# Mixture-of-experts output with w2 stationary and one PSUM bank per batch, token weights put on the first layer by DMA

## The chip, the cores and the metric

One Trainium2 chip, all 8 cores, each working on two of the sixteen batch elements, with no exchange between cores. The time is device microseconds of the slowest core, median of several runs. [...]

## What is computed

One transformer layer on `x` of shape (16, 512, 128): layer norm, an attention with 16 heads of 8, LoRA-added projections and a linear bias by position, and a residual; then layer norm, a mixture of 8 experts, and a residual. The change touches only the mixture:

```python
logits = xf @ gate_w + gate_b                       # (tokens, 8)
probs = softmax(logits); gates, expert_idx = top_k(probs, 2)
h = relu(einsum('nc,ech->neh', xf, w1) + b1)        # hidden, 256 per expert
expert_out = einsum('neh,ehc->nec', h, w2) + b2
weights = einsum('nk,nke->ne', gates, one_hot(expert_idx))
out = einsum('ne,nec->nc', weights, expert_out)
```

All experts are computed for all tokens; six of a token's eight weights are zero.

## The kernel before, in words

Everything is float32; the large products of attention scores and of the experts' first layer run in the one-pass form (fp32r), the first layer split in three products of high and low parts. The rest are plain float32 matmuls, which the profile shows as two records each. The instruction streams are written out by hand for each engine, with semaphores; nothing is reordered.

**Attention** runs in 32 steps (batch, group of 4 heads, quarter of 128 queries), as a software pipeline of 39 slots. In slot t TensorE makes the scores of step t for their maxima (`score`, L520, read by VectorE's `reduce_max`, L845), the turned scores of step t-6 (`score_t`, L536, read by ScalarE's exp, L737), and `weigh` (L552) of step t-7. Slots 32 to 38 have no scores of the first kind any more. Small jobs that share PSUM bank 7 (`pass_small`) are placed in slots by `small_in_slot`, and after attention by `SMALL_AFTER_HIDDEN` and `SMALL_AFTER_OUT`; each waits until the job before it in the list `SMALL` has been read out of the bank, so their order is fixed. Batch 0 of a core ends its attention at slot 29, so its residual, its second layer norm (`token_scales`, `normalise`, L818 to L834, on VectorE), its turned activations (`x2_0`, slot 34, L428), the split into high and low part (`split_x`) and its gate logits (`gate0`, slot 35) are made in the slots of batch 1.

**Experts.** There are 16 units of work, n = 8 b + e. `hidden(n)` (L578 to L580) makes two chunks of 128 hidden units by 512 tokens in PSUM, three matmuls of 512 columns each. ScalarE adds b1 and takes the relu (L800) into the buffers of `probs`, a ring of 8 chunks. `expert_out(n)` (L652) uses the hidden chunk as stationary operand: for each quarter of the tokens and each chunk, 128 by 128 weights loaded from `h` and 128 columns of w2 streamed, eight matmuls (16 records). VectorE adds the result, times the token's weight, to the sum (`add_expert`, L923, four instructions per expert). Three PSUM banks are used in turn. `expert_out` runs two units behind `hidden`. The hidden chunks of units 0 and 1 are made early, in slots 36 and 37 (`EARLY_IN_SLOT`), with VectorE's `early_relu` (L880).

The token weights come from `gate_logits`, ScalarE's `exp_logits` and `gate_weights` (L898 to L910, ranks by comparison). For batch 0 these run at slots 36 and 37; before the change nobody but `add_expert` and `wT0` waits for them. `wT0` and `wT1` (L477, four transposes; copied to SBUF by `copy_weights_turned`, L688, with the expert on the partition: 8 rows of 512) are used only for b2's share, four small matmuls (`b2_0`, `b2_1`, L433) and one addition (`add_b2`, L932).

Batch 1's ctx, attn, out, x2 and gate jobs run between the experts of batch 0.

**Queues.** All loads but five go out on SP's queue (L288 to L301), then SP moves rows of the projections between partitions (`place_group`, L321; const_rows, L308, 32 partitions to 32 partitions) and the maxima (L332). At the end SP waits for `y_added` and stores each batch (L343). POOL builds `own` (L377), per-head copies of K, used by `score` and `score_t`.

Of the kernel before, what the change touches and what calls it, by code (L numbers as in the profile page):

```python
# [27 lines left out]
P = 128  # L28
# [7 lines left out]
E = 8  # L36
# [53 lines left out]
SMALL_AFTER_HIDDEN = {2: "ctx1_0", 7: "gate1"}  # L90
SMALL_AFTER_OUT = {2: "ctx1_1", 3: "attn1", 4: "out1", 5: "wT0", 6: "x2_1", 7: "b2_0", 10: "wT1", 12: "b2_1"}
SMALL = [n for t in range(-1, SLOTS) for n in small_in_slot(t)] + \
        [d[n] for n in range(EXPERTS) for d in (SMALL_AFTER_HIDDEN, SMALL_AFTER_OUT) if n in d]
# [26 lines left out]
def layer(nc, d, out):  # L120
    with ExitStack() as ctx:
# [58 lines left out]
        b1 = sb("b1", [P, E * FC])  # L180
        b2 = sb("b2", [E, C])
        wT = [sb(f"wT{b}", [E, S]) for b in range(B)]
# [13 lines left out]
        early_h = w1[:, :, :].rearrange("p e f -> p (e f)")  # L196
        h = lambda m: early_h[:, m * S:(m + 1) * S] if m < EARLY else probs[:, (m - EARLY) % H_RING // J, (m - EARLY) % J, :]
# [37 lines left out]
        hidden_ready, early_h_ready, h_ready = sem("hidden_ready"), sem("early_h_ready"), sem("h_ready")  # L235
        y_ready, y_added = sem("y_ready"), sem("y_added")
        stored = sem("stored")

# [27 lines left out]
        def chunk_bias(m):  # L266
            return b1[:, m % (E * FC):m % (E * FC) + 1]

        def h_made(eng, m):

            if m < EARLY:
                eng.wait_ge(early_h_ready, m + 1)
            else:
                eng.wait_ge(h_ready, m - EARLY + 1)

        def hidden_bank(m):
            return PS[:, B_BANK + m % B_RING if m < EARLY else m % H_BANKS, :]
# [9 lines left out]
        def _(sp):  # L287
# [11 lines left out]
            sp.dma_start(b1[:, :], d["b1T"]).then_inc(b_in, 16)  # L299
            sp.dma_start(b2[:, :], d["b2"]).then_inc(b_in, 16)  # L300
# [47 lines left out]
        def _(pool):  # L348
# [37 lines left out]

            def place_v(b):
# [19 lines left out]
            for k in range(ACT_OWN + 1, GROUPS):  # L407
                build_own(k)
                if k == G:
                    split_w1()  # L410
                if k == G + 1:
                    for b in range(B):
                        residual(b)
# [3 lines left out]
        def _(pe):  # L417
# [19 lines left out]
            def pass_small(name):  # L437
                kind, _, rest = name.partition("_")
                b = int(name[-1]) if kind in ("x2", "b2") else int(kind[-1])
# [33 lines left out]
                elif kind.startswith("wT"):  # L473
                    fill(name)
                    pe.wait_ge(weight_ready, b + 1)
                    for q in range(QT):
                        last = pe.transpose(small[0:E, q * P:(q + 1) * P], weight[b][:, q, :], ident[:, :])  # L477
                elif kind == "b2":

                    fill(name)  # L480
                    last = tokens_times(wT[b], b2[:, :], P)
                else:
                    fill(name)
                    pe.wait_ge(gate_in, 16 * 2)
                    last = tokens_times(xnT[b], gate_w[:, :], E)
# [70 lines left out]
            def hidden(n):  # L556
# [6 lines left out]
                for c in range(FC):  # L563
                    m = FC * n + c
                    bank = hidden_bank(m)
                    if m < B_RING:

                        pe.wait_ge(probs_ready, LATE_B)
                    elif m < EARLY:
                        h_made(pe, m - B_RING)  # L570
                    elif m < EARLY + H_BANKS:

                        pe.wait_ge(probs_ready, J * STEPS)
                    else:

                        h_made(pe, m - H_BANKS)
# [25 lines left out]
            for t in range(SLOTS):  # L602
# [32 lines left out]
                if t in EARLY_IN_SLOT:  # L635
                    hidden(EARLY_IN_SLOT[t])


            def expert_out(n):
                e = n % E  # L640
                bank = PS[:, Y_BANK + n % Y_RING, :]
                h_made(pe, FC * (n + 1) - 1)
                if n == 0:
                    pe.wait_ge(w2_in, 16)

                    h_made(pe, EARLY - 1)
                if n >= Y_RING:

                    pe.wait_ge(y_added, n - Y_RING + 1)
                for q in range(QT):  # L650
                    for c in range(FC):
                        last = pe.matmul(bank[:, q * C:(q + 1) * C], h(FC * n + c)[:, q * P:(q + 1) * P], w2[:, FC * e + c, :],  # L652
                                         start=c == 0, stop=c == FC - 1)
                last.then_inc(y_ready, 1)

            for n in range(Y_LAG, EXPERTS + Y_LAG):
# [4 lines left out]
                expert_out(n - Y_LAG)  # L661
# [5 lines left out]
        def _(act):  # L667
# [90 lines left out]
            for t in range(SLOTS):  # L758
# [22 lines left out]
                if t == 37:  # L781
                    exp_logits(0)
            copy_ctx(B * PAIRS - 1)

            act.wait_ge(b_in, 16 * 2)
            for n in range(Y_LAG, EXPERTS):
                if n == 4:
                    copy_small("attn1", attnT)
                if n == 6:
                    copy_weights_turned(0)  # L790
                if n == 7:
                    copy_small("x2_1", xnT[1][:, :])
                if n == 11:
                    copy_weights_turned(1)
                for m in range(FC * n, FC * (n + 1)):
                    act.wait_ge(hidden_ready, m + 1)
                    if m - EARLY >= H_RING:

                        act.wait_ge(y_ready, n - H_RING // FC + 1)
                    act.activation(h(m), hidden_bank(m), ACT.Relu, bias=chunk_bias(m)).then_inc(h_ready, 1)  # L800
                if n == 7:
                    exp_logits(1)
# [3 lines left out]
        def _(dve):  # L806
# [69 lines left out]
            def early_relu(n):  # L876
                for m in range(FC * n, FC * (n + 1)):
                    dve.wait_ge(hidden_ready, m + 1)
                    dve.wait_ge(b_in, 16 * 2)
                    dve.tensor_scalar(h(m), hidden_bank(m), chunk_bias(m), 0.0, ALU.add, ALU.max).then_inc(early_h_ready, 1)  # L880
# [31 lines left out]

            def add_expert(n):
                b, e = n // E, n % E
                dve.wait_ge(y_ready, n + 1)
                if e == 0:
                    dve.wait_ge(weight_ready, b + 1)
                else:

                    dve.wait_ge(y_added, n)  # L920
                before = acc[b] if e else X1[b]
                for q in range(QT):
                    last = dve.scalar_tensor_tensor(out=acc[b][:, q, :], in0=PS[:, Y_BANK + n % Y_RING, q * C:(q + 1) * C],  # L923
                                                    scalar=weight[b][:, q, e:e + 1], in1=before[:, q, :],
                                                    op0=ALU.mult, op1=ALU.add)
                last.then_inc(y_added, 1)

            def add_b2(b, n):

                dve.wait_ge(small_filled, small_before(f"b2_{b}") + 1)  # L930
                dve.wait_ge(y_added, n + 1)
                dve.tensor_tensor(acc[b][:, :, :], small.rearrange("p (q c) -> p q c", q=QT), acc[b][:, :, :], ALU.add)\  # L932
                   .then_inc(small_emptied, 1)
                dve.wait_ge(small_emptied, small_before(f"b2_{b}") + 1)
# [49 lines left out]
            for t in range(SLOTS):  # L984
# [12 lines left out]
                if t < STEPS:  # L997
                    take_max(t, 1)
                if t == 32:
# [7 lines left out]
                if t in EARLY_IN_SLOT:  # L1007
                    early_relu(EARLY_IN_SLOT[t])
# [3 lines left out]
            for n in range(Y_LAG, EXPERTS + Y_LAG):  # L1012
                if n == 2:
                    scale_ctx(1, 0)
                if n == 7:
# [5 lines left out]
                if n == 13:  # L1021
                    add_b2(1, n - Y_LAG - 1)
                add_expert(n - Y_LAG)
                if n == 2:
                    scale_ctx(1, 1)
# [79 lines left out]
```

## Time and profile before

| | |
|---|---|
| Time, median of 3 runs | 203.43 us (203.07 to 203.68) |
| Span of the profiled execution, core 2 (longest) | 201.7 us |
| Spans of the eight cores | 197.2 to 201.7 us |
| TensorE matmul, busy (profile page) | 184.8 us, 92% of the span |
| TensorE weight loads, busy | 116.9 us, 58% |
| VectorE, busy | 131.8 us, 65% |
| ScalarE, busy | 115.1 us, 57% |
| GpSimd, busy | 54.3 us, 27% |
| Chain that ended last | PE 82%, DVE 7%, DMA 4%, ACT 2% |
| DMA moved | 8.18 MB, mean 41 GB/s |

The span runs from the first to the last instruction of a core; the measured time also holds what lies around it, and the execution profiled is not one of those timed. The page shows the core of 201.5 us; the rows further down are those of core 2. PE is TensorE's matmuls, PEld its weight loads, DVE VectorE, ACT ScalarE, POOL GpSimd, SPq the issue of DMAs on SP. Matmuls are pipelined: a record's own length (0.39 to 0.6 us) is longer than the time it holds the engine back, which the chain of waits shows.

### The profile page before, as it was taken

The page shows a single profiled execution, that of the slowest core. Times are in us where ns is not written, and L with a number is a line of the kernel's source. Part 1 is how long each engine was busy: PE and PEld are TensorE (multiplying, and loading weights), DVE is VectorE, ACT ScalarE, POOL GpSimd, SP SyncE. Part 2 cuts the span into 40 slices and gives each one's busy share as a digit, 9 for nine tenths or more (in the row PEclk, how much of TensorE's full clock was granted, in tenths as well). Part 3 has the DMA queues.
Part 4 walks back from the last instruction along what each step waited for, and adds up shares of the span by engine and source line. Part 5 has one row for each costly group of instructions (what it writes and reads, how often), then busy time and mean ns, then how long its engine had stood idle before and what let it go on. Part 6 is the DMA issues. An engine that isn't in the chain of part 4 may idle for free.

```text
span 201.5 us, 2849 instructions; the slowest of 8 cores (197.2 to 201.7 us)
## 1 busy us (share of the span) xinstructions
PE 184.8 (92%) x1012; PEld 116.9 (58%) x1012; DVE 131.8 (65%) x301; ACT 115.1 (57%) x204; POOL 54.3 (27%) x41
## 2 busy tenths in 40 slices
PE   0389998699999999999999999899999999999992
PEld 0362655344544445454555453345799998988991
DVE  0963489978787687877778875733855869243343
ACT  3141758677667686676856668885344443453320
POOL 8000164283899998438000000000000000000000
PEclk9999999999999999999999999999999999999998
DMA  4879514231203002000000000000000000100001
GB/s 122 189 209 268 123 39 106 52 98 46 61 0 79 2 20 65 0 7 0 3 0 0 8 0 2 3 3 0 2 0 3 0 0 3 52 0 0 5 0 52
DMA packets 8224, 8.18 MB, mean 41 GB/s; under 512 B 1865, under 2 KB 6161, under 8 KB 8082
## 3 DMA queue, kind: packets, MB, share of 16 engines
q1 hardware_dynamic: 7696, 7.40, 14.2%
q10 hardware_dynamic: 514, 0.60, 1.1%
q8 instruction: 8, 0.13, 0.3%
q14 instruction: 6, 0.05, 0.1%
HBM read 3.67 MB, written 0.52 MB: 21 GB/s over the span
## 4 chain that ended last, share of the span: by engine, by line
PE 82%; DVE 7%; DMA 4%; ACT 2%; issue 2%; SPq 1%; DVEq 0%
PE PS L536 16%; PE PS L652 14%; PE PS L552 14%; PE PS L520 13%; PE PS L578 4%; PE PS L580 4%; PE PS L579 4%; DVE rowmax L845 4%; PE PS L433 3%; DMA LB<-in_BT 3%; PE PS L509 2%; PE PS L492 2%; PE PS L428 2%; PE PS L590 1%; ACT probs L737 1%
## 5 line engine op out<-in xcount | busy, mean ns | idle before, releaser
L845 DVE TENSOR_REDUCE rowmax<-PS 128x2 f32<-128x1024 f32 x64 | 76.0, 1219 | 20.2 <-PE PS L520 20.2
L737 ACT ACTIVATE probs<-PS 128x512 f32<-128x512 f32 x128 | 70.9, 596 | 28.9 <-PE PS L536 27.0
L536 PE MATMUL PS<-Qst,own 128*128 128x512 f32 x128 | 50.2, 435 | 1.4 <-ACT probs L737 0.7
L520 PE MATMUL PS<-own,Qst 128*128 128x512 f32 x128 | 44.0, 425 | 1.5 <-DVE rowmax L845 1.3
L536 PEld LDWEIGHTS PS<-Qst,own 128*128 128x128 f32 x128 | 22.0, 188 | 36.0 <-ACT probs L737 31.6
L377 POOL TENSOR_SCALAR own<-Kst,head_mask 128x512 fp32r<-128x512 f32 x20 | 31.0, 1567 | 15.9 <-PE PS L536 11.6
L552 PE MATMUL PS<-probs,V 128*32 128x512 f32 x256 | 34.1, 605 | 0.0
L800 ACT ACTIVATE probs<-PS,b 128x512 f32<-128x512 f32 x28 | 19.2, 688 | 21.3 <-PE PS L580 20.7
L520 PEld LDWEIGHTS PS<-own,Qst 128*128 128x128 f32 x128 | 24.2, 194 | 11.5 <-DVE rowmax L845 4.2
L923 DVE SCALAR_TENSOR_TENSOR x_in<-PS,weight,x_in 128x128 f32<-128x128 f32 x56 | 15.9, 346 | 20.1 <-PE PS L652 19.9
L652 PEld LDWEIGHTS PS<-w,probs 128*128 128x128 f32 x224 | 26.8, 192 | 1.0
L652 PE MATMUL PS<-w,probs 128*128 128x128 f32 x224 | 27.0, 275 | 0.0
L578 PE MATMUL PS<-whole_hi,w_hi 128*128 128x512 f32 x32 | 13.8, 433 | 0.0
L580 PE MATMUL PS<-whole_hi,w_lo 128*128 128x512 f32 x32 | 12.7, 397 | 0.0
L579 PE MATMUL PS<-whole_lo,w_hi 128*128 128x512 f32 x32 | 12.6, 395 | 0.0
L398 POOL TENSOR_TENSOR whole_lo<-full,whole_hi 128x512 fp32r<-128x512 f32 x4 | 5.1, 1274 | 24.2 <-ACT whole_hi L704 24.2
L552 PEld LDWEIGHTS PS<-probs,V 128*32 128x32 f32 x256 | 5.0, 108 | 9.6 <-issue 8.2
L585 PE MATMUL PS<-LB,LA 8*128 8x128 f32 x8 | 2.1, 436 | 8.3 <-DMA LB<-in_BT 8.3
L578 PEld LDWEIGHTS PS<-whole_hi,w_hi 128*128 128x128 f32 x32 | 6.0, 189 | 1.8 <-issue 0.8
L580 PEld LDWEIGHTS PS<-whole_hi,w_lo 128*128 128x128 f32 x32 | 6.0, 188 | 1.4
L585 PEld LDWEIGHTS PS<-LB,LA 8*128 8x128 f32 x8 | 1.8, 323 | 8.3 <-DMA LB<-in_BT 8.3
L579 PEld LDWEIGHTS PS<-whole_lo,w_hi 128*128 128x128 f32 x32 | 6.1, 191 | 0.8
(97 smaller groups left out, 152.5 us busy)
## 6 DMA issues: line engine op xcount, KB each, us to landing
w<-in_w SPq DMA_DIRECT2D x1, 1024.0 KB, 11.1
Kst<-whole_hi SPq DMA_DIRECT2D x14, 64.0 KB, 2.0
Qst<-whole_hi SPq DMA_DIRECT2D x14, 64.0 KB, 2.0
x_in<-in_x SPq DMA_DIRECT2D x2, 256.0 KB, 4.0
full<-in_consts ACTq DMA_DIRECT2D x1, 512.0 KB, 7.9
out<-x_in SPq DMA_DIRECT2D x2, 256.0 KB, 2.3
Kst<-whole_lo SPq DMA_DIRECT2D x7, 64.0 KB, 2.0
Qst<-whole_lo SPq DMA_DIRECT2D x7, 64.0 KB, 2.0
```

Of the source, the lines that this page charges most:

```text
L377: pool.tensor_scalar(own_k(k, j), Kst[b][:, g, :].bitcast(F32), head_mask[:, j:j + 1], None, ALU.mult)\
L520: pe.matmul(PS[:, j, :], Qst[b][:, g, q * P:(q + 1) * P], own_k(t // QT, j), start=True, stop=True)\
L536: pe.matmul(st_bank(n), own_k(w // QT, i)[:, q * P:(q + 1) * P], Qst[b][:, g, :], start=True, stop=True).then_inc(st_ready, 1)
L552: last = pe.matmul(ctx_bank[32 * j:32 * j + 32, :], values[:, at:at + 32], probs[:, w % PROBS_RING, j, :], start=first, stop=last_one)
L578: pe.matmul(bank, w1_hi[:, e, cols], x_hi[b], start=True, stop=False)
L579: pe.matmul(bank, w1_hi[:, e, cols], x_lo[b], start=False, stop=False)
L580: pe.matmul(bank, w1_lo[:, e, cols], x_hi[b], start=False, stop=True).then_inc(hidden_ready, 1)
L652: last = pe.matmul(bank[:, q * C:(q + 1) * C], h(FC * n + c)[:, q * P:(q + 1) * P], w2[:, FC * e + c, :], start=c == 0, stop=c == FC - 1)
L737: act.activation(probs[:, w % PROBS_RING, i, :], st_bank(n), ACT.Exp)\
L800: act.activation(h(m), hidden_bank(m), ACT.Relu, bias=chunk_bias(m)).then_inc(h_ready, 1)
L845: dve.reduce_max(rowmax[k % 2][:, 2 * p:2 * p + 2, q], PS[:, 2 * p:2 * p + 2, :], AX_X).then_inc(max_taken, 1)
L923: last = dve.scalar_tensor_tensor(out=acc[b][:, q, :], in0=PS[:, Y_BANK + n % Y_RING, q * C:(q + 1) * C], scalar=weight[b][:, q, e:e + 1], ...
```

## The change

What it does:

- w2 becomes the stationary operand of `expert_out`: two float32 matmuls of 512 token columns per expert, one per chunk, and all experts of a batch add up in one PSUM bank (bank 4 for batch 0, bank 5 for batch 1). The sum is therefore turned (channel on the partition): after the last expert of a batch ScalarE copies it to SBUF, TensorE turns it with four transposes (`y0`, `y1`) and VectorE adds the residual (`finish`).
- The token weight is multiplied onto the hidden chunk. Since relu(x + b) w = max(x, -b) w + b w for w not negative, VectorE makes each chunk with one instruction (`weighted_hidden`: max with -b1, times the token weight), two per expert; ScalarE's relu and VectorE's `add_expert` are gone.
- The token weights must lie on all 128 partitions for that. For each expert SP issues a DMA that reads row e of `wT` (one partition, 2 KB) 128 times and writes it to a 128 by 512 tile, 256 KB, in the buffers of `own`: 8 DMAs for each batch, a semaphore each.
- b1's share is joined with b2: `b2p`, sixteen small matmuls in slot 31 (8 columns of `b1_apart` stationary, 128 columns of w2 streamed), gives b1 times w2 for each expert; VectorE adds b2 (`all_b2`), and one matmul per batch (`b2_all` stationary, 512 columns of `wT`) opens the bank's sum. `add_b2` is gone. `b1_apart` (64 KB) is one more load on SP, and POOL negates b1.
- The early hidden chunks in slots 36 and 37 are gone. `wT0` moves to slot 38; batch 1's small jobs move up, `wT1` from after unit 10 to after `hidden(7)`.

The diff, cut to its core:

```diff
-EARLY_IN_SLOT = {36: 0, 37: 1}
-EARLY = FC * len(EARLY_IN_SLOT)
-Y_BANK, Y_RING = 4, 3
+Y_BANK = 4
...
-             29: ["out0"], 34: ["x2_0"], 35: ["gate0"]}.get(t, [])
+             29: ["out0"], 31: ["b2p"], 34: ["x2_0"], 35: ["gate0"], 38: ["wT0"]}.get(t, [])
...
-SMALL_AFTER_HIDDEN = {2: "ctx1_0", 7: "gate1"}
-SMALL_AFTER_OUT = {2: "ctx1_1", 3: "attn1", 4: "out1", 5: "wT0", 6: "x2_1", 7: "b2_0", 10: "wT1", 12: "b2_1"}
+SMALL_AFTER_HIDDEN = {0: "ctx1_0", 1: "ctx1_1", 2: "attn1", 3: "out1", 5: "x2_1", 6: "gate1", 7: "wT1"}
+SMALL_AFTER_OUT = {E + Y_LAG - 1: "y0", EXPERTS + Y_LAG - 1: "y1"}
...
+        def token_weights(b, e):
+
+            n = E * b + e
+            return own[:, n // J, n % J, :].bitcast(F32)
...
+            sp.dma_start(b1_apart[:, :, :], d["b1_apart"].rearrange("p (m e) -> p m e", e=E)).then_inc(b_in, 16)
...
             for b in range(B):
 
-                sp.wait_ge(y_added, E * (b + 1))
+                sp.wait_ge(small_emptied, small_before(f"wT{b}") + 1)
+                sp.wait_ge(st_ready, J * STEPS)
+                for e in range(E):
+                    sp.dma_start(token_weights(b, e), wT[b][e:e + 1, :].unsqueeze(1).to_broadcast([1, P, S])).then_inc(spread_in[b][e], 16)
+            for b in range(B):
+
+                sp.wait_ge(small_emptied, small_before(f"y{b}") + 1)
                 sp.dma_start(out[b].rearrange("(q p) c -> p q c", p=P), acc[b][:, :, :]).then_inc(stored, 16)
...
-                elif kind == "b2":
+                elif name == "b2p":
 
                     fill(name)
-                    last = tokens_times(wT[b], b2[:, :], P)
+                    pe.wait_ge(b_in, 16 * 3)
+                    pe.wait_ge(w2_in, 16)
+                    for m in range(E * FC):
+                        last = pe.matmul(small[0:E, 0:C], b1_apart[:, m, :], w2[:, m, :], start=m == 0, stop=m == E * FC - 1)
+                elif kind in ("y0", "y1"):
+
+                    fill(name)
+                    pe.wait_ge(y_copied, b + 1)
+                    for q in range(QT):
+                        last = pe.transpose(small[:, q * P:(q + 1) * P], xnT[b][:, q * P:(q + 1) * P], ident[:, :])
...
             def expert_out(n):
-                e = n % E
-                bank = PS[:, Y_BANK + n % Y_RING, :]
-                h_made(pe, FC * (n + 1) - 1)
+                b, e = n // E, n % E
+                bank = y_bank(b)
...
-                if n >= Y_RING:
-
-                    pe.wait_ge(y_added, n - Y_RING + 1)
-                for q in range(QT):
-                    for c in range(FC):
-                        last = pe.matmul(bank[:, q * C:(q + 1) * C], h(FC * n + c)[:, q * P:(q + 1) * P], w2[:, FC * e + c, :],
-                                         start=c == 0, stop=c == FC - 1)
+                    pe.wait_ge(probs_ready, J * STEPS)
+                if e == 0:
+
+                    pe.wait_ge(small_emptied, small_before(f"wT{b}") + 1)
+                    pe.wait_ge(small_emptied, small_before("b2p") + 1)
+                    pe.matmul(bank, b2_all[:, :], wT[b][:, :], start=True, stop=False)
+                pe.wait_ge(h_ready, FC * (n + 1))
+                for c in range(FC):
+                    last = pe.matmul(bank, w2[:, FC * e + c, :], h(FC * n + c), start=False, stop=e == E - 1 and c == FC - 1)
...
-            for n in range(Y_LAG, EXPERTS + Y_LAG):
+            for n in range(EXPERTS + Y_LAG):
                 if n < EXPERTS:
                     hidden(n)
                 if n in SMALL_AFTER_HIDDEN:
                     pass_small(SMALL_AFTER_HIDDEN[n])
-                expert_out(n - Y_LAG)
+                if n >= Y_LAG:
+                    expert_out(n - Y_LAG)
...
+                if t == 38:
+                    copy_weights_turned(0)
...
-                    act.activation(h(m), hidden_bank(m), ACT.Relu, bias=chunk_bias(m)).then_inc(h_ready, 1)
...
+            def copy_y(b):
+                act.wait_ge(y_ready, E * (b + 1))
+                act.activation(xnT[b][:, :], y_bank(b), ACT.Copy).then_inc(y_copied, 1)
...
+            def weighted_hidden(n):
+
+                b, e = n // E, n % E
                 for m in range(FC * n, FC * (n + 1)):
                     dve.wait_ge(hidden_ready, m + 1)
...
+                    dve.wait_ge(spread_in[b][e], 16)
+                    if m >= H_RING:
+
+                        dve.wait_ge(y_ready, n - H_RING // FC + 1)
+                    dve.scalar_tensor_tensor(out=h(m), in0=hidden_bank(m), scalar=minus_b1[:, m % (E * FC):m % (E * FC) + 1],
+                                             in1=token_weights(b, e), op0=ALU.max, op1=ALU.mult).then_inc(h_ready, 1)
+
+            def all_b2():
+
+                dve.wait_ge(small_filled, small_before("b2p") + 1)
+                dve.wait_ge(b_in, 16 * 3)
+                dve.tensor_tensor(b2_all[:, :], small[0:E, 0:C], b2[:, :], ALU.add).then_inc(small_emptied, 1)
+
+            def finish(b):
+
+                dve.wait_ge(small_filled, small_before(f"y{b}") + 1)
+                dve.tensor_tensor(acc[b][:, :, :], small.rearrange("p (q c) -> p q c", q=QT), X1[b][:, :, :], ALU.add)\
+                   .then_inc(small_emptied, 1)
...
-            for n in range(Y_LAG, EXPERTS + Y_LAG):
-                if n == 2:
-                    scale_ctx(1, 0)
-                if n == 7:
-                    split_x(1)
-                    gate_logits(1)
-                if n == 8:
-                    add_b2(0, n - Y_LAG - 1)
-                    gate_weights(1)
...
+            for n in range(EXPERTS):
+                if n in (0, 1):
+                    scale_ctx(1, n)
                 if n == 4:
                     add_out(1)
                     token_scales(X1[1:2])
                     normalise(X1[1], xn[1], 0)
+                if n == 6:
+                    split_x(1)
+                if n == 7:
+                    gate_logits(1)
+                    gate_weights(1)
+                weighted_hidden(n)
+                if n == E + 1:
+                    finish(0)
+            finish(1)
```

## Rows read from the trace of the kernel before

**Rows 1.** Windows of the experts' stage, core 2, with the column heads.

```profile
core 2: us, PE busy (x) PEld busy (x) DVE busy (x) ACT busy (x) POOL busy (x), PEclk, DMA share, GB/s
142.40:161.00 18.60, 18.60 (x138) 17.12 (x135) 12.83 (x63) 8.61 (x13) 0.00 (x0) 1.00 0.00 1
...
176.00:192.30 16.30, 16.30 (x112) 14.62 (x112) 6.42 (x21) 6.62 (x10) 0.00 (x0) 1.00 0.03 9
```

**Rows 2.** Chain that ended last, 140 to 202 us: start, length, what.

```profile
189.24 1.78 PE PS L652 x16
191.02 0.23 PE PS L578
...
192.43 5.37 PE PS L652 x48
...
198.43 0.52 DVE x_in L923 x2
```

**Rows 3.** The same chain, 120 to 142 us.

```profile
122.98 0.44 PE PS L536
...
125.17 0.28 DVE nm_lo L849
...
129.47 1.12 DVE xn L834 x4
...
130.73 0.63 PE PS L428 x4
```

**Rows 4.** Timeline of slots 36 to 38 and the gate weights: start, length, engine, line.

```profile
136.54 0.60 ACT L737 ACTIVATE probs<-PS 128x512 f32<-128x512 f32 x1 [0.32 <-PE PS L536]
...
138.17 1.57 ACT L737 ACTIVATE probs<-PS 128x512 f32<-128x512 f32 x3 [1.03 <-PE PS L536]
...
140.56 0.22 ACT L749 ACTIVATE gates<-logits 128x32 f32<-128x32 f32 x1
...
141.37 1.06 PE L552 MATMUL PS<-probs,V 128*32 128x512 f32 x8
142.14 0.18 DVE L898 TENSOR_REDUCE tiny<-gates 128x4 f32<-128x32 f32 x1
...
144.59 0.19 DVE L910 SCALAR_TENSOR_TENSOR weight<-rank,gates 128x32 f32<-128x32 f32 x1
```

**Rows 5.** Groups of instructions by form: busy us, mean ns, idle before.

```profile
L932 DVE TENSOR_TENSOR x_in<-PS,x_in 128x512 f32<-128x512 f32 x2 | 1.4, 692 | 0.2
...
L688 ACT ACTIVATE wT<-PS 8x512 f32<-8x512 f32 x2 | 1.2, 587 | 3.1 <-PE PS L477 3.1
...
L969 DVE SCALAR_TENSOR_TENSOR Kst<-PS,stack_bias,lo_rows_hi 128x512 fp32r<-128x512 f32 x1 | 0.8, 751 | 4.0 <-ACT lo_rows_hi L696 4.0
```

**Rows 6.** Chain that ended last, 26 to 46 us, early in attention.

```profile
29.20 0.86 PE PS L509 x2
30.06 0.89 PE PS L433 x8
...
39.81 0.43 PE PS L520
...
42.96 0.24 PE PS L520
```

**Rows 7.** DMA issues: kind, count, KB each, median us from issue to landing.

```profile
out<-x_in SPq DMA_DIRECT2D x2, 256.0 KB, 2.3
...
Qst<-const_rows SPq DMA_DIRECT2D x1, 256.0 KB, 7.1
```

**Rows 8.** Windows: weight loads; const_rows transfers; a stretch after waits. Columns as above.

```profile
12.75:13.75 1.00, 0.65 (x4) 0.25 (x2) 0.96 (x6) 1.00 (x1) 0.00 (x0) 1.00 1.08 369
21.00:22.00 1.00, 1.00 (x4) 0.48 (x3) 0.82 (x2) 1.00 (x2) 0.00 (x0) 1.00 1.27 217
36.30:39.70 3.40, 2.66 (x8) 1.70 (x9) 2.95 (x3) 1.29 (x3) 0.08 (x1) 0.80 0.27 68
```

**Rows 9.** Timeline of SP's queue: start, length of the issue.

```profile
125.48 0.63 SPq L332 DMA_DIRECT2D Qst<-nm_hi  x1
```

More of the change, by code:

```diff
@@ L86, in small_in_slot @@
     return names
-SMALL_AFTER_HIDDEN = {2: "ctx1_0", 7: "gate1"}
-SMALL_AFTER_OUT = {2: "ctx1_1", 3: "attn1", 4: "out1", 5: "wT0", 6: "x2_1", 7: "b2_0", 10: "wT1", 12: "b2_1"}
+SMALL_AFTER_HIDDEN = {0: "ctx1_0", 1: "ctx1_1", 2: "attn1", 3: "out1", 5: "x2_1", 6: "gate1", 7: "wT1"}
+SMALL_AFTER_OUT = {E + Y_LAG - 1: "y0", EXPERTS + Y_LAG - 1: "y1"}
 SMALL = [n for t in range(-1, SLOTS) for n in small_in_slot(t)] + \
-        [d[n] for n in range(EXPERTS) for d in (SMALL_AFTER_HIDDEN, SMALL_AFTER_OUT) if n in d]
+        [d[n] for n in range(EXPERTS + Y_LAG) for d in (SMALL_AFTER_HIDDEN, SMALL_AFTER_OUT) if n in d]
 def small_before(name):
@@ L180, in layer @@
         b1 = sb("b1", [P, E * FC])
+        minus_b1 = sb("minus_b1", [P, E * FC])
+        b1_apart = sb("b1_apart", [P, E * FC, E])
         b2 = sb("b2", [E, C])
+        b2_all = sb("b2_all", [E, C])
         wT = [sb(f"wT{b}", [E, S]) for b in range(B)]
@@ L234, in layer @@
         logits_ready, exps_ready, weight_ready = sem("logits_ready"), sem("exps_ready"), sem("weight_ready")
-        hidden_ready, early_h_ready, h_ready = sem("hidden_ready"), sem("early_h_ready"), sem("h_ready")
-        y_ready, y_added = sem("y_ready"), sem("y_added")
+        hidden_ready, h_ready = sem("hidden_ready"), sem("h_ready")
+        minus_b1_ready = sem("minus_b1_ready")
+        spread_in = [[sem(f"spread{b}_{e}_in") for e in range(E)] for b in range(B)]
+        y_ready, y_copied = sem("y_ready"), sem("y_copied")
         stored = sem("stored")
+        def token_weights(b, e):
+            n = E * b + e
+            return own[:, n // J, n % J, :].bitcast(F32)
         def v_copy(b):
@@ L264, in slot_of_step, with y_bank @@
             return t // BSTEPS, t // QT % G, t % QT
[L266 to L274, printed above, removed]
         def hidden_bank(m):
[L277 removed]
+            return PS[:, m % H_BANKS, :]
+        def y_bank(b):
+            return PS[:, Y_BANK + b, :]
         def st_bank(n):
@@ L438, in pass_small @@
                 kind, _, rest = name.partition("_")
-                b = int(name[-1]) if kind in ("x2", "b2") else int(kind[-1])
+                b = 0 if name == "b2p" else int(name[-1]) if kind == "x2" else int(kind[-1])
                 if kind.startswith("xn"):
@@ L782, in _ @@
                     exp_logits(0)
+                if t == 38:
+                    copy_weights_turned(0)
             copy_ctx(B * PAIRS - 1)
[L785 to L790, printed above, removed]
-                if n == 7:
[L792 to L799, printed above, removed]
-                    act.activation(h(m), hidden_bank(m), ACT.Relu, bias=chunk_bias(m)).then_inc(h_ready, 1)
-                if n == 7:
-                    exp_logits(1)
+            def copy_y(b):
+                act.wait_ge(y_ready, E * (b + 1))
+                act.activation(xnT[b][:, :], y_bank(b), ACT.Copy).then_inc(y_copied, 1)
+            copy_small("attn1", attnT)
+            copy_small("x2_1", xnT[1][:, :])
+            exp_logits(1)
+            copy_weights_turned(1)
+            for b in range(B):
+                copy_y(b)
         @block.vector
@@ L911, in gate_weights @@
                                          in1=p, op0=ALU.is_lt, op1=ALU.mult).then_inc(weight_ready, 1)
[L913 to L934, printed above, removed]
             def biases():
@@ L998, in _ @@
                     take_max(t, 1)
+                if t == 31:
+                    all_b2()
                 if t == 32:
@@ L1087 @@
     arrays["b1T"] = ffn("b1").reshape(E * FC, P).T
+    apart = np.zeros((P, E, FC, E), ffn("b1").dtype)
+    for e in range(E):
+        apart[:, e, :, e] = ffn("b1")[e].reshape(FC, P).T
+    arrays["b1_apart"] = apart.reshape(P, E * FC * E)
     arrays["w2"] = ffn("w2")
```

32 lines of the change are left out of this document (10 added, 22 removed).

## The prediction, made blind

> **What bounds the kernel now.** I read the windows of the experts' stage first: TensorE is busy for the whole of both, its weight loads for 17.12 of 18.60 us and 14.62 of 16.30, VectorE and ScalarE for 39 to 69 and 41 to 46%, and the DMA engines are idle (1 to 9 GB/s) [rows 1]. Then the chain of waits: from the end of attention to the last 1.1 us it is TensorE without a gap, per expert six matmuls of 0.23 us (1.4) and `expert_out` at 1.78 [rows 2]. At the end three `expert_out` run alone (5.37 us to 197.80), VectorE adds 1.15 us more, and the store ends the span at 201.7 [rows 2]. So a microsecond taken from TensorE here is a microsecond won, and anything that TensorE must wait for is one lost. Ahead of that, slots 31 to 35 hang on another chain: the last score, the last maximum (`nm_lo` at 125.17), the layer norm of batch 0, done at 130.59, and `x2_0` right behind it [rows 3]. In slots 36 and 37 ScalarE waits for TensorE, 1.03 us before the three exps at 138.17, because the early hidden chunks stand in between [rows 4].
>
> **The parts, on the clock of this execution.**
>
> *w2 stationary.* Eight products of 128 columns take 1.78 us. The new form is two float32 products of 512 columns; the chain has one at full clock, two records in 0.86 us [rows 6], so 1.72. The same columns are streamed, only 64 records instead of 256: 16 x 0.06 = 1.0 us won. VectorE's new instruction has the form of L969, 0.75 us, 1.5 per expert [rows 5] against TensorE's 3.1, and the relu that leaves ScalarE and the additions that leave VectorE lay beside TensorE: nothing. The two b2 products: 0.86 each for about 1.1 now, 0.4 won.
>
> *`b2p` in slot 31.* Sixteen products are 32 records of 128 columns; eight such took 0.89 [rows 6]: 3.55 us. It stands between the last scores and `max7`, so it pushes the chain of [rows 3]; ScalarE has two exps left by then, so nothing covers it. Between 0 (if it slid into waits further on) and 3.9, I take 3.5.
>
> *No early hidden.* The exps run on: 136.54 + 0.60 + 1.57 + 0.60 = 139.3, `weigh` starts at 139.4, not 141.37 [rows 4], 2.0 won; the twelve matmuls come back behind attention, 2.8 lost.
>
> *The token weights become a condition.* Today `gate_weights` is covered by hidden chunks. Now: exp of the logits at 139.55 (0.22 long), VectorE 2.64 us (142.14 to 144.78 today), so 142.25; `wT0` 0.64 and its copy 0.59 [rows 4, 5]: 143.5, plus 3.5 from `b2p`: SP issues the first spread at 147.0. TensorE stands in `wT0` for 1.8 us; behind it there are two hidden units and two ctx jobs, and the third unit needs a bank that `weighted_hidden(0)` empties. VectorE stands in its wait for the spread, with `scale_ctx`, batch 1's layer norm and its gates queued behind it. On SP only the two stores stand behind the spreads. `all_b2` makes VectorE wait in slot 31; behind it is `negmax_rest`, which needs the later `max7` anyway.
>
> *The spread itself* is the disputed price: 256 KB, read 128 times from one partition. No row shows a transfer that narrow at its source. From below: 256 KB at the best rate seen, 369 GB/s onto 128 partitions [rows 8], 0.7 us, with the issue (0.63 [rows 9]) as the pace; a store of that size lands 2.3 us after issue [rows 7]. From above: const_rows goes from 32 partitions to 32, and while these four transfers drain (with the last of w2 among them) the engines are all busy yet move 217 GB/s [rows 8], and 256 KB land after 7.1 us [rows 7]; shared evenly that is 6.8 GB/s per partition, 38.6 us per spread. The row shows that narrow ends cost. What shape does the cost have? A quarter of the partitions gives 0.59 of the rate, not a quarter: partitions are served in lanes, and 32 of them sit on about half of the sixteen. Eight lanes at 217 are 27.1 GB/s each, close to one engine's share of 369, 23.1. One source partition sits on one lane: 262144 B / 27.1 = 9.7 us per spread, and the eight of a batch follow one another. I take 9.7, as const_rows is the nearest row: SBUF at both ends, and narrow. The writing end, 128 partitions, is wide; that the narrow reading end counts alike is the step I can't show.
>
> [...]
>
> **The sum, forecast.** 9.7 us per expert is three times TensorE's 3.1, so the stage is paced by DMA. First issue 147.0; fixed part of a landing 1.6 (2.3 less 0.7); 16 x 9.7 = 155.2: the last spread lands at 303.8. Batch 1's eight follow without a gap: `wT1` hangs on VectorE's seventh unit, about 4 us of gates after it, and SP issues about when batch 0's eighth transfer is through (225). Then two chunks 1.5, last `expert_out` 1.72 + 0.2, copy 0.6, `y1` 0.64, addition 0.7 [rows 5]: 309.2. TensorE then works 3.1 us in 9.7. After waits of TensorE the trace has a stretch at a mean granted clock of 0.80 [rows 8] in which matmuls take 0.43 for 0.24 later [rows 6], the 1.2 GHz level; at that level the tail costs 2.2 more: 311.4. Store 2.7 as today: span 314.1. The median stands 1.7 above the profiled span of 201.7, so **316 us**. `b1_apart`'s load (one more issue ahead of const_rows) and POOL's negation cost nothing: build and `place_group` of group 1 come later; without that cover, 0.6.
>
> **Rivals.**
>
> *The spread is hidden* (reading one partition 128 times costs no more than a wide read; anything up to 3.1 us per expert). For it: the write end is wide, and each engine reads the same 2 KB again. Against: const_rows. Then TensorE still bounds: `b2p` +3.5, slots -2.0 and +2.8, `wT0` +1.8, first landing +0.5, `wT1` (gates 4.2 us behind 3.1 of cover and a bit) +1.3, `y0` waiting for its copy, and its transposes +1.3, `expert_out` -1.0, b2 -0.4, tail (copy, transposes, addition for four additions) +1.1: +8.9, **212 us**.
>
> *Dearer source.* At 6.8 GB/s per partition 28.9 us more for each of 16: about 780 us. Or two lanes side by side (rows 0 to 3 and 4 to 7): 4.85 us, about 238.
>
> *Faster than before.* TensorE's weight loads are busy 92% of the stage [rows 1]; if the 1.78 us were set by them and not by the columns, a record of 512 columns at 0.23, as the one-pass form has, makes `expert_out` 0.94: 13.4 won instead of 1.0. With a hidden spread 200 us. The point that decides is 0.29 us per record, and spreads under 3.1. The L509 pair at 0.43 per record [rows 6] speaks against it.
>
> **How the numbers follow.** 9.7 per spread 0.66; hidden 0.20; between them 0.03; dearer 0.07; records cheap 0.03; the last 0.01 for cancellations near zero. A measurement tells 0.3% (0.6 us) from no change. Every case but the cheap records is slower: slower 0.95, same 0.02, faster 0.03. The forecast's own range is 312 (`b2p` at nothing) to 330 (lanes at 25.1 GB/s, halfway between 23.1 and 27.1: 10.4 us, 11.9 more, and the upper `b2p`). That holds about 0.65, so the range reaches down to the hidden case: **210 to 330**, which leaves out the dearer and the faster one.
>
> **What would show it.** Right: a new DMA landing about 10 us behind its predecessor, DMA engines busy through the whole stage at some 27 GB/s, `weighted_hidden` waiting 8 us for it sixteen times, TensorE's clock down in between, 3.5 us of `b2p` ahead of `max7`. Wrong: spreads that land every 0.7 to 3 us; then TensorE is dense again, with gaps at `wT0`, `wT1` and `y0` alone. Records of `expert_out` under 0.3 us apart would mean the third rival.

## The result, and the profile after

314.47 us (314.07 to 315.05) stand against 203.56 us for the kernel before, measured beside it: a ratio of 1.544 [1.539, 1.549], half as long again. The profiled execution has a span of 312.0 us on core 5, the longest (the eight lie between 308.7 and 312.0), so the median stands 2.5 us above it. The forecast was 316 us. One execution of experiment 6, 271.3 us, is left out below: cores 0 to 3 showed a lower granted clock of TensorE in it (0.82 to 0.87 of full speed) than cores 4 to 7 (0.91 to 0.93).

A spread is one of the sixteen 256 KB transfers of token weights; it lands when its semaphore reports it complete.

The page of that core, cut to four rows of slices (7.8 us each), one group and one kind of transfer:

```profile
PE   0799799999999999996246573930496435775463
...
PEclk9999989999999999999859767765597897657755
DMA  6792232021000000000899989988489999998831
GB/s 147 195 243 63 69 87 54 2 53 38 14 4 3 0 4 1 2 3 0 28 27 28 27 33 32 28 26 27 22 26 27 27 27 37 27 27 26 35 39 35
...
L898 DVE SCALAR_TENSOR_TENSOR probs<-PS,minus_b,own 128x512 f32<-128x512 f32 x32 | 22.6, 746 | 119.1 <-issue 76.3
...
own<-wT SPq DMA_DIRECT2D x16, 256.0 KB, 31.3
```

Up to the nineteenth slice the page looks much as before. From the twentieth on the DMA engines are mostly eight or nine tenths busy and move some 27 GB/s, TensorE is mostly busy for 3 to 7 tenths where it was dense [rows 1], and its granted clock, as the mean of a slice, mostly lies between 0.5 and 0.8 of full speed; from 266 to 270 us it is 0.50. VectorE's new instruction takes 0.746 us, and VectorE stands idle for 119.1 us in front of it.

VectorE's timeline in the experts' stage, `weighted_hidden` alone (two instructions a line; in brackets the wait before them):

```profile
159.41 1.41 DVE L898 SCALAR_TENSOR_TENSOR probs<-PS,minus_b,own 128x512 f32<-128x512 f32 x2 [10.03 <-DMA own<-wT]
169.19 1.41 DVE L898 SCALAR_TENSOR_TENSOR probs<-PS,minus_b,own 128x512 f32<-128x512 f32 x2 [7.65 <-DMA own<-wT]
179.01 1.41 DVE L898 SCALAR_TENSOR_TENSOR probs<-PS,minus_b,own 128x512 f32<-128x512 f32 x2 [8.42 <-DMA own<-wT]
188.03 1.41 DVE L898 SCALAR_TENSOR_TENSOR probs<-PS,minus_b,own 128x512 f32<-128x512 f32 x2 [7.60 <-DMA own<-wT]
...
217.36 1.41 DVE L898 SCALAR_TENSOR_TENSOR probs<-PS,minus_b,own 128x512 f32<-128x512 f32 x2 [7.31 <-DMA own<-wT]
224.04 1.41 DVE L898 SCALAR_TENSOR_TENSOR probs<-PS,minus_b,own 128x512 f32<-128x512 f32 x2 [1.79 <-DMA own<-wT]
236.04 1.41 DVE L898 SCALAR_TENSOR_TENSOR probs<-PS,minus_b,own 128x512 f32<-128x512 f32 x2 [10.58 <-issue]
...
300.92 1.41 DVE L898 SCALAR_TENSOR_TENSOR probs<-PS,minus_b,own 128x512 f32<-128x512 f32 x2 [5.47 <-issue]
```

The starts are 9.8 us apart, against TensorE's 3.1 per expert [rows 2]. Two places differ: from row 2 to row 3 of `wT`'s eight it is 9.0, and the last of each batch comes 6.7 to 6.9 us after its predecessor. Between the batches there are 12.0 us.

The chain that ended last, at `b2p`, at the first issues of either batch, and at the end:

```profile
123.65 3.59 PE PS L497 x32
...
146.05 0.61 PE PS L490 x4
...
147.30 0.56 SPq L346
...
147.90 0.58 SPq L346
...
148.53 6.82 SPq L346
...
155.38 9.74 SPq L346
...
224.06 0.47 SPq L346
...
302.38 3.79 PE PS L668 x4
...
306.20 0.61 ACT xnT L805
...
306.94 1.10 PE PS L503 x4
...
308.06 0.69 DVE x_in L910
```

The chain shows `b2p` at its price, the first spread issued at 147.30 behind `wT0` and its copy, and SP standing in the issue itself from the third spread on, 9.7 us from the fourth. At the end `expert_out`, 1.72 us at full clock [rows 6], takes 3.79 at a granted clock of 0.50, and the four transposes 1.10.

### The profile page after: what moved, and what is told of

It reads as the page before. It is cut to its first block, busy times and chain, and to the rows that moved or that the text cites. A ratio compares the mean times of both kernels' runs of the same rounds, so it can differ in the third digit from the quotient of the medians.

```text
span 312.0 us, 2462 instructions; the slowest of 8 cores (308.7 to 312.0 us)
## 1 busy us (share of the span) xinstructions
PE 221.6 (71%) x848; PEld 116.1 (37%) x848; DVE 134.0 (43%) x266; ACT 97.0 (31%) x178; POOL 54.5 (17%) x42
## 4 chain that ended last, share of the span: by engine, by line
PE 36%; SPq 27%; DMA 22%; DVE 7%; issue 4%; ACT 3%; ACTq 1%; DVEq 0%
SPq L346 27%; DMA own<-wT 18%; PE PS L558 11%; PE PS L574 9%; PE PS L542 8%; DMA full<-in_consts 3%; DVE rowmax L855 2%; PE PS L514 1%; PE PS L668 1%; PE PS L497 1%; PE PS L446 1%; ACT probs L753 1%; PE PS L531 1%; PE PS L441 1%; ACT const_rows L696 1%
## 5 line engine op out<-in xcount | busy, mean ns | idle before, releaser
L898 DVE SCALAR_TENSOR_TENSOR probs<-PS,minus_b,own 128x512 f32<-128x512 f32 x32 | 22.6, 746 | 119.1 <-issue 76.3
L595 PE MATMUL PS<-whole_hi,w_hi 128*128 128x512 f32 x32 | 20.2, 631 | 48.2 <-DVE probs L898 48.2
L668 PE MATMUL PS<-probs,w 128*128 128x512 f32 x64 | 44.5, 834 | 7.3 <-DVE probs L898 7.3
L595 PEld LDWEIGHTS PS<-whole_hi,w_hi 128*128 128x128 f32 x32 | 8.6, 268 | 60.0 <-DVE probs L898 57.9
L668 PEld LDWEIGHTS PS<-probs,w 128*128 128x128 f32 x64 | 17.0, 279 | 26.6 <-issue 14.9
L805 ACT ACTIVATE xnT<-PS 128x512 f32<-128x512 f32 x2 | 1.2, 598 | 81.6 <-PE PS L668 81.6
L597 PE MATMUL PS<-whole_hi,w_lo 128*128 128x512 f32 x32 | 17.3, 542 | 0.0
L596 PE MATMUL PS<-whole_lo,w_hi 128*128 128x512 f32 x32 | 17.3, 540 | 0.0
L700 ACT ACTIVATE xnT<-PS 128x512 f32<-128x512 f32 x4 | 2.4, 589 | 31.6 <-PE PS L441 31.6
L597 PEld LDWEIGHTS PS<-whole_hi,w_lo 128*128 128x128 f32 x32 | 8.8, 276 | 2.4
L596 PEld LDWEIGHTS PS<-whole_lo,w_hi 128*128 128x128 f32 x32 | 8.8, 275 | 1.7 <-issue 0.5
## 6 DMA issues: line engine op xcount, KB each, us to landing
own<-wT SPq DMA_DIRECT2D x16, 256.0 KB, 31.3
out<-x_in SPq DMA_DIRECT2D x2, 256.0 KB, 12.1
```

Source lines behind the costliest of these rows:

```text
L595: pe.matmul(bank, w1_hi[:, e, cols], x_hi[b], start=True, stop=False)
L596: pe.matmul(bank, w1_hi[:, e, cols], x_lo[b], start=False, stop=False)
L597: pe.matmul(bank, w1_lo[:, e, cols], x_hi[b], start=False, stop=True).then_inc(hidden_ready, 1)
L668: last = pe.matmul(bank, w2[:, FC * e + c, :], h(FC * n + c), start=False, stop=e == E - 1 and c == FC - 1)
L898: dve.scalar_tensor_tensor(out=h(m), in0=hidden_bank(m), scalar=minus_b1[:, m % (E * FC):m % (E * FC) + 1], in1=token_weights(b, e), op0=A ...
```

## The experiments

Two theories stood against each other: the change is slow because of the narrow source of the spreads, or because of something else that came with it (the new order, the new operands, the 256 KB written 16 times). What a kernel changes of the computation is said once with its edit.

**1. The same transfers from 128 partitions.** All that is changed is what the spreads read; the weights on the first layer are then other numbers.

```diff
-  sp.dma_start(token_weights(b, e), wT[b][e:e + 1, :].unsqueeze(1).to_broadcast([1, P, S]))
+  sp.dma_start(token_weights(b, e), Qst[0][:, e % G, :].bitcast(F32))
```

> Every spread reads a tile of 128 partitions (rows of Qst, so the weights on the first layer are wrong numbers) instead of one row of wT; the count, size, writing end and issue of the 16 DMAs stay. If the narrow reading end is the price (one partition, one lane of 27 GB/s), a spread falls from 9.7 to about 1 us, TensorE bounds the stage again, and the time is the hidden case, 212 us (209 to 215). If the bytes or the writing end are the price, it stays at 314.

213.52 us, ratio 1.049 [1.044, 1.054]. The page of the slowest core, clock, transfers and their landing (5.3 us a slice):

```profile
PEclk9999999999999999999999999996999999999998
...
GB/s 116 198 200 240 142 81 58 86 69 78 0 53 25 6 75 0 6 0 5 0 3 3 0 2 3 5 0 16 380 2 0 3 0 376 72 0 3 0 0 51
...
own<-Qst SPq DMA_DIRECT2D x16, 256.0 KB, 2.6
```

The same bytes into the same buffers, by the same queue, land in 2.6 us instead of 31.3, nearly a whole batch in one slice at 376 to 380 GB/s, and the granted clock is back but for one slice. 101 of the 111 us lost go with the narrow source; some 10 are the rest of the change.

**2. The eight rows through HBM.** `wT` is stored to HBM (16 KB) and each spread reads its row there, 128 times; the kernel's output is what it was.

```diff
+  sp.dma_start(scratch[b], wT[b][:, :]).then_inc(bounced[b], 16)
+  sp.wait_ge(bounced[b], 16)
...
-  sp.dma_start(token_weights(b, e), wT[b][e:e + 1, :].unsqueeze(1).to_broadcast([1, P, S]))
+  sp.dma_start(token_weights(b, e), scratch[b, e:e + 1, :].broadcast_to([P, S]))
```

> wT of a batch (16 KB) is stored to HBM first, and the eight spreads read their 2 KB row there, 128 times each; all else as in the changed kernel. Narrow end in SBUF as the price: as e1 plus one store's landing of about 2.3 us ahead of the first spread, 214.5 us (212 to 218). If reading one row over and over is the price wherever it lies, it stays near 314.

221.54 us, ratio 1.088 [1.082, 1.093]: 7 us more than expected, yet 93 less than the change. So it is not that one row is read 128 times, but that it is read out of one partition of SBUF. Spans of two cores, and the landing:

```profile
core 0: 211.3 us, clock 0.992
core 1: 220.2 us, clock 0.969
```

```profile
own<-scratch SPq DMA_DIRECT2D x16, 256.0 KB, 6.7
```

The median landing on core 1 is 6.7 us, and the cores lie between 211.3 and 220.2. Core 1 issues its first spread 2.1 us later than core 0 and waits 5.24 us for it instead of 3.11; TensorE then works there at a granted clock of 0.50 to 0.58 from 155 to 165 us, where core 0 keeps 1.00, and the second batch is issued 9.2 us later.

**3 and 4. Two queues.** Half of a batch's spreads go out on ScalarE's queue: rows 4 to 7 in one kernel, the odd rows in the other.

```diff
-  for e in range(E):
+  for e in range(E // 2):            # the other: range(0, E, 2)
...
+  for e in range(E // 2, E):         # the other: range(1, E, 2)
+      act.dma_start(token_weights(b, e), wT[b][e:e + 1, :].unsqueeze(1).to_broadcast([1, P, S])).then_inc(spread_in[b][e], 16)
```

> Same DMAs, but rows 0 to 3 go out on SP's queue and rows 4 to 7 on ScalarE's, at the same time. If four neighbouring partitions share a lane, the two queues use two lanes: a batch's spreads take 4 x 9.7 = 39 us instead of 77, batch 1's begin at about 205, and the time is about 264 us (255 to 272). If all reading of SBUF by DMA has one limit, or each transfer one limit by order of issue, it stays at 314.

> As e3, but even rows on SP's queue and odd rows on ScalarE's, so that the two transfers in flight read neighbouring partitions. If the lane is shared by four partitions, nothing is won: 314 us (308 to 322). If every partition has a limit of its own, two run side by side and it is as e3, about 264.

283.27 us, ratio 1.392 [1.383, 1.400], with rows 0 to 3 against 4 to 7; 322.44 us, ratio 1.584 [1.574, 1.594], with even against odd, just above the range expected: its second batch is issued at 231.14 us, 7 later than in the changed kernel. The GB/s row of the page, first the one, then the other:

```profile
GB/s 133 215 268 123 62 92 60 1 57 9 52 5 0 4 0 5 1 2 4 0 19 38 46 43 55 54 37 6 2 0 27 38 52 48 53 58 53 10 0 39
```

```profile
GB/s 153 223 203 59 68 77 51 35 18 51 2 2 3 2 2 1 4 1 17 27 27 27 27 34 26 28 26 25 2 27 27 27 26 35 27 27 27 32 39 34
```

Two queues alone bring nothing: 27 GB/s. Two queues on rows from either side of partition 4 reach 53 to 58, which is twice 27. The 27 GB/s are therefore a limit neither of the queue, which moved 376 to 380 in experiment 1, nor of the engines. They belong to a group of source partitions, a lane, in which 0 to 3 lie together and 4 to 7 do too. The gain fell short of the 264 us expected. A batch takes 50 us from its first issue to its last landing where 39 had been reckoned, as its first four slices hold only 19 to 46 and 27 to 52 GB/s. Rows 4 to 7 also land before they are needed: row 3 of the second batch lands at 258.78 us, and the four units behind it follow at TensorE's pace.

**5. One queue, other order.** The rows are issued as 0, 4, 1, 5, 2, 6, 3, 7; nothing else changes.

```diff
-  for e in range(E):
+  for e in (0, 4, 1, 5, 2, 6, 3, 7):
```

> The changed kernel, source in wT again, one queue, but the spreads of a batch issued in the order 0, 4, 1, 5, 2, 6, 3, 7, so that neighbours in the queue read different groups of four partitions. Three transfers are in flight at a time. If the engines can be in different transfers, the two lanes overlap and the time falls to 265 to 300 us. If the engines go through the queue in step, or all reading has one limit, 314.

276.41 us, ratio 1.358 [1.350, 1.365]: the order of one loop is worth 38 us. The GB/s row reaches 53 to 58 as with two queues:

```profile
GB/s 136 184 247 122 95 63 68 61 1 59 5 57 2 2 4 0 5 0 1 5 1 12 27 44 57 55 53 47 11 2 9 28 42 58 53 54 57 46 0 39
```

**6. Rows four partitions apart, one queue.** A small transfer first moves the rows to partitions 0, 4, 8 ... 28 of a buffer that attention has done with; SBUF has no room left for one of their own.

```diff
+  sp.dma_start(Qst[0][0:4 * E:4, b, :].bitcast(F32), wT[b][:, :]).then_inc(moved[b], 16)
+  sp.wait_ge(moved[b], 16)
...
-  sp.dma_start(token_weights(b, e), wT[b][e:e + 1, :].unsqueeze(1).to_broadcast([1, P, S]))
+  sp.dma_start(token_weights(b, e), Qst[0][4 * e:4 * e + 1, b, :].bitcast(F32).unsqueeze(1).to_broadcast([1, P, S]))
```

> The changed kernel, but the eight rows of each batch's turned weights are first moved by one small transfer (16 KB) to partitions 0, 4, 8 ... 28 of a buffer that attention has done with, and the spreads read them from there; one queue, in the old order. My theory (a source partition is served by one lane of about 27 GB/s, four neighbouring partitions share one, and a queue has about three transfers under way): up to three lanes at once, some 80 GB/s in the GB/s row, three landings per 9.7 us, which is TensorE's 3.1 us per expert; with a landing of 9.7 us ahead of each batch, 220 to 232 us. Rival A (one transfer after another, wherever the rows lie: one queue is the bound): 27 GB/s and some 316 us. Rival B (no more than two transfers overlap, whichever lanes): 54 GB/s and about 270 us.

259.6 us, a single execution, so without an interval. My figure, 220 to 232, falls. Rival B holds in its rate, 54 GB/s; its time was 10 us too long. Windows, columns as in [rows 1]:

```profile
150.00:155.00 5.00, 0.00 (x0) 0.00 (x0) 0.00 (x0) 0.00 (x0) 0.00 (x0) 0.93 0.88 26
155.00:160.00 5.00, 0.04 (x1) 0.05 (x1) 0.85 (x2) 0.00 (x0) 0.00 (x0) 0.50 0.92 43
160.00:170.00 10.00, 10.00 (x18) 5.32 (x19) 2.65 (x5) 0.60 (x1) 0.00 (x0) 0.50 0.80 50
170.00:180.00 10.00, 8.92 (x33) 5.69 (x32) 5.49 (x18) 0.00 (x0) 0.00 (x0) 0.93 0.83 53
180.00:190.00 10.00, 7.32 (x23) 4.86 (x24) 6.01 (x17) 0.60 (x1) 0.00 (x0) 0.66 0.89 57
```

One lane's rate at first, then two lanes' and no more, although each next row lies four partitions further on.

**7. Rows four partitions apart, two queues.** The same, with the odd rows on ScalarE's queue.

```diff
+  for e in range(1, E, 2):
+      act.dma_start(token_weights(b, e), Qst[0][4 * e:4 * e + 1, b, :].bitcast(F32).unsqueeze(1).to_broadcast([1, P, S])).then_inc(spread_in[b][e], 16)
```

> The rows on partitions 0, 4, 8 ... 28 as in the run before, but the odd rows are issued on ScalarE's queue. On one queue the eight spreads of a batch took some 42 us at 50 to 57 GB/s: two lanes at work, where three transfers were thought to be under way. Theory A (the queue is the bound: what one queue has under way reaches two lanes): two queues reach four lanes, some 105 GB/s in the GB/s row, a batch's spreads in about 21 us, 222 to 235 us in all. Theory B (the bound lies behind the queues, in the DMA engines, and two queues share it): 50 to 57 GB/s again, a batch in 40 us, 255 to 270 us.

258.60 us, ratio 1.264 [1.255, 1.273]. Windows again:

```profile
150.00:155.00 5.00, 0.00 (x0) 0.00 (x0) 0.00 (x0) 0.00 (x0) 0.00 (x0) 0.81 0.90 27
155.00:160.00 5.00, 0.00 (x0) 0.00 (x0) 0.00 (x0) 0.00 (x0) 0.00 (x0) 0.50 0.89 45
160.00:165.00 5.00, 0.00 (x0) 0.00 (x0) 0.00 (x0) 0.00 (x0) 0.00 (x0) 0.50 0.81 55
165.00:170.00 5.00, 2.51 (x6) 2.04 (x7) 3.28 (x6) 0.00 (x0) 0.00 (x0) 0.50 0.76 90
170.00:175.00 5.00, 5.00 (x9) 2.01 (x9) 0.68 (x2) 0.60 (x1) 0.00 (x0) 0.50 0.91 96
```

Theory A has the rate (96 GB/s is between three and four times 27), Theory B the time. The rate climbs only within the batch, from 27, and a batch is short, so it ends about when the rate is reached. The first spread to land comes 11.3 us after its issue in either batch, much as in the changed kernel (12.0), and that of the other queue 7.5 us behind it; in batch 0 the one that came second was row 0, for which VectorE waits first, 18.75 us after its issue. Why the rate climbs so slowly, and why one queue stays at 50 to 57 GB/s, was not shown.

The time holds something else too, which neither theory priced. From the chain of waits, in batch 1:

```profile
197.02 0.51 ACTq L811
...
217.26 4.80 ACTq L811
222.11 0.60 ACT xnT L817
222.85 1.09 PE PS L506 x4
```

ScalarE stands in its own four issues until 222.06 us, and the copy for `y0` stands behind them in its order, so TensorE is idle for 20.57 us before `y0`, although three spreads of batch 1 have landed by 220.93. How much of the 258.60 us this costs was not tested, so the time does not decide for Theory B.

**8 to 11. The other 10 us, with the wide source of experiment 1.** Left out or moved one after the other: fifteen of the sixteen products of `b2p` (b1's share is then left out); `wT0` from slot 38 to after `hidden(0)`, `wT1` to after `expert_out(5)`, `y0` to after `hidden(10)`, with VectorE's `finish(0)` one unit later; on top of that the whole `b2p`, with `all_b2`, from slot 31 to slot 5; and at last spreads that do not wait for the turned weights.

```diff
-  for m in range(E * FC):
-      last = pe.matmul(small[0:E, 0:C], b1_apart[:, m, :], w2[:, m, :], start=m == 0, stop=m == E * FC - 1)
+  last = pe.matmul(small[0:E, 0:C], b1_apart[:, 0, :], w2[:, 0, :], start=True, stop=True)
```

> e1 (wide source) with 15 of the 16 small matmuls of b2p left out, so b1's share of the output is left out too. If b2p stands uncovered ahead of the last maximum, as the sum has it, 30 records of 0.111 go: 3.3 us less than e1, ratio to before 1.033 instead of 1.049. If waits further on cover it, 1.049 stays.

210.23 us, ratio 1.033 [1.027, 1.039], as expected: `b2p` in slot 31 costs what its records cost, 3.3 us by the medians (the intervals allow 1.6 more or less).

```diff
-  SMALL_AFTER_HIDDEN = {0: "ctx1_0", 1: "ctx1_1", 2: "attn1", 3: "out1", 5: "x2_1", 6: "gate1", 7: "wT1"}
-  SMALL_AFTER_OUT = {E + Y_LAG - 1: "y0", EXPERTS + Y_LAG - 1: "y1"}
+  SMALL_AFTER_HIDDEN = {0: "wT0", 1: "ctx1_1", 2: "attn1", 3: "out1", 5: "x2_1", 6: "gate1", 10: "y0"}
+  SMALL_AFTER_OUT = {0: "ctx1_0", 7: "wT1", EXPERTS + Y_LAG - 1: "y1"}
```

> e1 with three small jobs moved behind work that TensorE has anyway: wT0 after hidden(0) instead of ahead of it, wT1 after expert_out(5) instead of ahead of it, y0 after hidden(10) instead of right behind expert_out(7). If the sum priced these waits rightly (1.4 of the 1.8, 1.3 and 0.9 us), 3.6 us less than e1, ratio 1.031. If another wait comes in at once (the first spread lands later, the bank of hidden(2)), 1.049 to 1.042.

211.90 us, ratio 1.041 [1.036, 1.046]: 1.6 us won by the medians where 3.6 were expected. The chain shows what took the place of the wait removed at `wT0`:

```profile
146.79 0.61 PE PS L490 x4
...
147.43 0.60 ACT wT L704
...
148.04 2.40 DMA own<-Qst
...
150.57 0.76 DVE probs L898
...
151.38 0.50 PE PS L595
```

TensorE no longer waits for `wT0`'s place but for the third hidden unit's bank, which `weighted_hidden(0)` frees after the landing.

```diff
-  29: ["out0"], 31: ["b2p"], 34: ["x2_0"]
+  5: ["b2p"], 29: ["out0"], 34: ["x2_0"]
```

> e6 with b2p in slot 5, where TensorE waits for VectorE's maxima; nothing left out by that. If TensorE's waits there cover half of its 3.55 us or more, 1.5 to 3 us less than e6, ratio 1.016 to 1.024: about 207.5 us. Even so above before, because the hidden chunks of two units, the gate weights and the turn at the end stay on the path: that a cheap spread alone makes the design faster than before would need under 1.0.

210.11 us, ratio 1.034 [1.027, 1.041]: 1.8 us less than the run before it by the medians, which would be half of `b2p` covered in slot 5; as the two intervals overlap, that is likely and not shown. The absolute figure missed, because the run it builds on did.

```diff
-  sp.wait_ge(small_emptied, small_before(f"wT{b}") + 1)
   sp.wait_ge(st_ready, J * STEPS)
```

> The wide source with b1 times w2 in slot 5 and the small jobs later, but the spreads are issued as soon as their buffers are free, without waiting for the turned weights (what they carry is a stand-in either way). Theory: the wait for the token weights is what TensorE still pays at the start of the experts: its third hidden unit (148.84 us in the run with the wait) would follow the second without the landing, 2.5 us earlier, since the transposes of the weights still hold TensorE until 144.25 us: 207.6 us, ratio about 1.02. Rival (the wait is covered, and the rest of the loss lies in the stream of the experts and in the tail): 209.6 to 210.6 us, ratio 1.03 to 1.035.

209.63 us, ratio 1.030 [1.023, 1.038], not to be told from the run before it: the rival, not the theory. The chain:

```profile
143.92 0.61 PE PS L489 x4
...
144.56 0.59 ACT wT L703
145.14 0.49 ACT full L760
...
145.76 0.63 PE PS L473 x4
...
201.38 0.02 issue
201.40 0.60 ACT xnT L804
```

`ctx1_0` stands right behind `wT0` in TensorE's order, and waits for ScalarE's copy of `full`, which stands behind that of `wT`. One wait hid another. This execution (span 207.1) is still 5.4 us longer than that of before (201.7), and the positions tell where: the last `weigh` ends within 0.5 us of before; to the end of the last `expert_out` it is 3.6 us later (201.38 against 197.80), with the two hidden units that were made early (2.8) and that wait in it; and copy, transposes, addition and store take 5.7 us where the additions and the store took 3.9. No version tried is faster than the kernel before.

## Why the prediction was right

**First issue.** Said 147.0, came at 147.30: `b2p` 3.55 worked out, 3.59 in the chain and 3.3 by leaving it out. The 142.25 in that sum takes 139.55 as the end of the logits' exp; with 139.55 as its start, as written, it would be 142.41.

**The spread.** This was the disputed step, that a narrow reading end counts like const_rows' narrow ends. It holds: 9.8 us for 9.7 said, and experiment 1 takes the same bytes to 2.6 us. The division of const_rows' 217 GB/s by eight lanes gave 27.1 GB/s; the GB/s row has 27. The eight were an estimate from 217 of 369 GB/s [rows 8]; how many lanes 32 partitions reach, no run shows. That it fits so closely is partly luck: the load of w2, issued at 12.80 us and landed at 23.96, was under way in the same window, so the 217 are not const_rows alone. The rival at 6.8 GB/s per partition, 780 us, falls with it.

**The sum of spreads.** Last landing said at 303.8, seen at 300.92, by errors that partly cancel. The first landing takes 12.1 us after its issue, 0.8 more than 9.7 and the 1.6 taken as its fixed part, and the issue was 0.3 late: +1.1. "Without a gap" failed: SP issued batch 1 at 224.06, when the last spread of batch 0 had landed, and the first landing of batch 1 stands 12.0 us behind its predecessor: +2.3. Ten steps of 9.8 instead of 9.7 are +0.9. Against that, the step from row 2 to row 3 was 9.0 (-1.4 for two), and that to row 7, the last of each batch, 6.7 to 6.9 (-5.8). The prediction had no step for either. Rows 3 and 7 are the last of their groups of four. From 185 to 187 us the DMA engines moved 48 GB/s and from 187 to 188 70, so row 4 was already being read from its own lane while row 3 came to its end; such an overlap is what experiments 3 and 5 widen to tens of microseconds. Why the last of a batch comes so much sooner was not tested.

**The tail.** 7.6 us from the last landing to the end of the addition were said, 2.2 of them for a lower clock; 7.8 came. No run shows the 1.2 GHz of that sum: what the trace has in its place is a granted clock of 0.50 of full speed from 302.4 to 308 us, where the four records of `expert_out` take 3.79 us for 1.72. The store then took 3.2, not 2.7. So the span came out at 312.0 and not 314.1, and the median stood 2.5 us above it and not 1.7: that 316 lies so close to 314.47 is in part luck. The range of 210 to 330 held the hidden case as well and tells nothing between the two; the 9.8 us per spread and the 27 GB/s do.

**The rivals.** Spreads hidden: 212 said, 213.5 measured with the wide source, so that sum was right to 1.5 us, though not in its parts: the three small jobs, 3.6 us by the terms, gave back 1.6, since the first landing takes over from `wT0`. Two lanes side by side, 238 us, was too cheap: with rows 0 to 3 and 4 to 7 on two queues 283, as two lanes are reached only after the start of each batch, and batch 1 is issued 18 us after the last landing of batch 0. Cheap records: no, `expert_out` is four records in 1.72 us at full clock in the run with the wide source, as L509's pair said.

## What to carry to other kernels

Price a transfer by its reading end as well as by its writing end: an SBUF source of one partition gave 27 GB/s here, though the destination had 128, and 256 KB from it cost 9.8 us, which only a stage with more work than that per transfer can cover. Where such a spread is needed, the order in which the rows are issued and the partitions on which they lie can change its rate (27 GB/s in the changed kernel, 53 to 58 in experiment 5, 50 to 57 in experiment 6); and the first landing, 11 to 12 us here of the 50 that a batch took in experiment 3, counts beside the rate when a batch is short. An engine that issued such transfers stood in the issue, and what was behind it in its order waited: the copy for `y0` in experiment 7, from 197.02 to 222.06 us. Work put on the path between attention and the experts (`b2p`, 3.3 us) cost its full length, while a wait taken away there uncovered the next one in experiments 9 and 11.

## What the runs showed of the hardware, unexpected

- The DMA engines' busy share did not tell how much they moved: 0.90 at 27 GB/s in one window of experiment 7, 0.91 at 96 in another.
- SP stood in the issue from a batch's third spread on: 6.82 us in the third, 9.74 in the fourth. With 31.3 us from issue to landing and a landing every 9.8, some three were under way. What was queued behind them on SP waited: the first batch's store, its addition begun at 247.2 us, was issued at 280.31.
- The first transfers of two queues did not land together: in experiment 7 one landed 11.3 us after its issue and the other 7.5 us behind it; in experiment 6, with one queue, the first landed after 11.3 us too.
- Back from a wait, TensorE's matmuls ran at half the clock at first: in experiment 7 the granted clock is 0.50 in the four windows from 155 to 175 us, idle for the first two, and a matmul of `hidden` takes 0.43 us there against 0.23 to 0.24 from 177 us on. So the starved stage was slow twice: it waited, and then it worked at half speed.
